# Products with V over up to 51 moving columns instead of 17 in a fused decoder kernel

### What is the reference?

```python
def _L1_xattn_ref(queries, keys, values, valid_lens, Wq, Wk, Wv, Wo):
    q = jnp.einsum('bsd,hde->bhse', queries, Wq)
    k = jnp.einsum('bsd,hde->bhse', keys, Wk)
    v = jnp.einsum('bsd,hde->bhse', values, Wv)
    scores = jnp.einsum('bhqe,bhke->bhqk', q, k) / math.sqrt(HD)
    ...
    scores = jnp.where(mask[:, None, None, :], jnp.float32(-1000000.0), scores)
    attn = jax.nn.softmax(scores, axis=-1)
    out = jnp.einsum('bhqk,bhke->bhqe', attn, v)
    out = out.transpose(0, 2, 1, 3).reshape(queries.shape[0], queries.shape[1], H * HD)
    return out @ Wo
...
x = _layernorm(x + _L1_attn_ref(x, ...), axis=-1)
x = _layernorm(x + _L1_xattn_ref(x, ctx_1024, ctx_1024, mask_B_ik0, L1_xattn_Wq, ...), axis=-1)
x = _layernorm(x + _L1_ffn_ref(x, ...), axis=-1)
```

### What does the change do?

Each matmul with V takes the columns of up to three neighbouring heads of V, from its own head on, up to the end of its half of 8 heads, and writes as many columns of the bank. The columns beyond the first 17 are products of this head's probabilities with other heads' values; the matmuls of those heads, which come later in the step, write the same columns again with their own results. Within each half the heads are taken in ascending order. Per half, six heads move 51 columns, one 34 and one 17. The number and order of the instructions, their stationary operands and their semaphores stay.

```diff
                         for quad in range(QUADS):
                             for i in range(4):
                                 head = head_at(quad, i)
-                                last = nc.tensor.matmul(bank[0:S, head * (HD + 1):(head + 1) * (HD + 1)], probsT[:, j % 2, quad, i, :],
-                                                        v_rows[:, j % 2, 0, head, :], start=True, stop=True)
+                                beyond = min(head + 3, head // HP * HP + HP)
+                                last = nc.tensor.matmul(bank[0:S, head * (HD + 1):beyond * (HD + 1)], probsT[:, j % 2, quad, i, :],
+                                                        v_rows[:, j % 2, 0, head:beyond, :].rearrange("k h e -> k (h e)"), start=True, stop=True)
                         last.then_inc(to_dve.full, 1)
```

### What does the profiler show before the change?

The page is one execution under the profiler, slowest core; times in us unless marked ns, Lnnn a source line. Parts: engine busy times, 40 slices in busy tenths (PEclk is TensorE's granted clock), DMA queues, the critical chain, the costliest instruction groups (busy, mean ns, idle before and its releaser), DMA issues. The chain is left out here.

```text
span 3092.2 us, 48875 instructions
## 1 busy us (share of the span) xinstructions
PE 2650.3 (86%) x14958; PEld 2151.0 (70%) x14958; DVE 1751.4 (57%) x3811; ACT 1244.7 (40%) x2877; POOL 387.2 (13%) x278
## 2 busy tenths in 40 slices
PE   6888888849999999999999996258888889888886
PEld 3666666549888888888888885136666666666665
DVE  1322233245666666666666665537676776767754
ACT  2333322234444444444444441225454454544543
POOL 0000000121111111111111110011121211112110
PEclk9999999879999999999999998577977878788786
DMA  5222222002232322222222223300000000000000
GB/s 145 64 65 64 64 64 58 29 24 65 73 86 77 82 76 76 76 76 76 76 76 76 76 75 101 67 4 14 16 5 14 7 16 16 5 14 7 18 8 7
DMA packets 170853, 157.93 MB, mean 51 GB/s; under 512 B 32866, under 2 KB 164460, under 8 KB 170764
## 3 DMA queue, kind: packets, MB, share of 16 engines
q1 hardware_dynamic: 166668, 153.29, 18.8%
q10 hardware_dynamic: 4096, 3.67, 0.4%
HBM read 82.44 MB, written 7.34 MB: 29 GB/s over the span
## 5 line engine op out<-in xcount | busy, mean ns | idle before, releaser
L899 PE MATMUL experts_bank<-experts_w,experts_slotsT 128*128 128x256 f32 x2048 | 480.2, 380 | 0.8 <-DMA experts_bias<-in_L_ffn_b 0.8
L899 PEld LDWEIGHTS experts_bank<-experts_w,experts_slotsT 128*128 128x128 f32 x2048 | 383.1, 190 | 52.8 <-DMA experts_bias<-in_L_ffn_b 1.2
L1043 DVE SCALAR_TENSOR_TENSOR mixed<-mixed,experts_rescale,experts_bank 112x257 f32<-112x257 f32 x512 | 234.2, 475 | 228.0 <-PE experts_bank L909 227.7
L868 PE MATMUL experts_bank<-experts_phi,x2T 128*112 128x128 f32 x2048 | 251.8, 278 | 46.0 <-DMA experts_phi<-in_L_ffn_phi 32.0
L909 PE MATMUL experts_bank<-experts_y,experts_combineT 128*112 128x257 f32 x1024 | 285.4, 384 | 3.7 <-DMA experts_y<-experts_y_mixed 1.9
L868 PEld LDWEIGHTS experts_bank<-experts_phi,x2T 128*112 128x112 f32 x2048 | 242.2, 181 | 54.4 <-issue 34.9
L879 PE MATMUL experts_bank<-experts_dispatch,X 112*128 112x128 f32 x2048 | 260.0, 278 | 3.9 <-POOL experts_dispatch L1058 3.9
L879 PEld LDWEIGHTS experts_bank<-experts_dispatch,X 112*128 112x128 f32 x2048 | 254.9, 194 | 11.5 <-POOL experts_dispatch L1058 4.2
L1058 POOL TENSOR_TENSOR experts_dispatch<-experts_dispatch,experts_factors 112x1024 f32<-112x1024 f32 x48 | 112.0, 2364 | 1030.6 <-DVE experts_factors L1017 1030.6
L1034 DVE TENSOR_TENSOR experts_y_mixed<-experts_bank,experts_bias 128x512 f32<-128x512 f32 x256 | 176.1, 688 | 114.6 <-PE experts_bank L899 101.2
L923 ACT ACTIVATE experts_slotsT<-experts_bank 128x512 f32<-128x512 f32 x256 | 152.8, 597 | 175.0 <-PE experts_bank L879 175.0
(11 more groups left out here) (310 smaller groups left out, 4452.5 us busy)
## 6 DMA issues: line engine op xcount, KB each, us to landing
experts_y<-experts_y_mixed SPq DMA_DIRECT2D x1024, 64.0 KB, 2.0
experts_w<-in_L_ffn_W SPq DMA_DIRECT2D x16, 1024.0 KB, 5.5
attn_key_scale<-in_x SPq DMA_DIRECT2D x32, 448.0 KB, 9.0
attn_ctx_rows<-in_ctx SPq DMA_DIRECT2D x8, 1500.0 KB
experts_bias<-in_L_ffn_b SPq DMA_DIRECT2D x16, 512.0 KB, 6.3
attn_bias<-in_fside_BxSxS SPq DMA_DIRECT2D x8, 656.2 KB, 19.2
short_ctx_rows<-in_ctx SPq DMA_DIRECT2D x32, 128.0 KB, 2.1
attn_x_in<-in_x SPq DMA_DIRECT2D x8, 448.0 KB, 11.1
```

Of the source, the lines that this page charges most:

```text
L868: last = nc.tensor.matmul(bank[0:S, i * SLOTS:(i + 1) * SLOTS], x2T[:, k, b * S:(b + 1) * S], phi[:, k, :], start=(k == 0), stop=(k == DC ...
L899: last = nc.tensor.matmul(bank[:, i * D:(i + 1) * D], slotsT[:, k, (2 * pair + i) % HELD, n, :], w[:, n, k, :], start=(k == 0), stop=(k == ...
L1043: nc.vector.scalar_tensor_tensor(sums, sums, rescale[:, j:j + 1], outs.banks[j % 2][0:S, 0:D + 1], ALU.mult, ALU.add).then_inc(outs.moved, 1)
```

### What were the times without the change?

| | |
|---|---|
| median of 3 runs | 3080.85 us (3069.35 to 3090.86) |
| profiled execution, its own time | 3094.24 us |
| its span | 3092.2 us |
| TensorE matmuls busy (PE) | 2650.3 us, 86% |
| TensorE weight loads busy (PEld, beside PE) | 2151.0 us, 70% |
| VectorE busy (DVE) | 1751.4 us, 57% |
| ScalarE busy (ACT) | 1244.7 us, 40% |
| mean granted TensorE clock | 0.887 |

### What was expected?

The prediction took TensorE to set much of the decoder's pace, with its clock as the lever: 38 us from blocks at full clock, adjusted for faster neighbours and VectorE's pacing to about 33 net, gave 3048 us, range 3008 to 3088.

### Did it help?

The kernel now needs 0.93% less time.

The kernel with the wide products takes 3048.74 us (median of 20 runs, 3037.32 to 3075.82) against 3078.93 us (median of 20 runs, 3069.35 to 3090.86). The ratio is 0.9907, 95% interval [0.9889, 0.9925]: 0.9% faster, some 30 us.

The account below looks back on a forecast made before the run.

Parts of the forecast that it names:

- the granted clock: Decoder products with V: stretches granted 0.54 and 0.50 may recover with more streaming; otherwise the time stays near 3080 us.
- faster by over 1%: Outcome for the whole kernel, given chance 0.48, against 0.42 for within 1% and 0.10 for slower.
- the added columns cost next to nothing: In the products with V, about 45 mean columns instead of 17 hide behind weight loads; direct cost near zero.
- the bound: Elsewhere, eight records with 128 moving columns took 1.16 us, 145 ns each at most; their loads took 0.97 us.
- The way to a slower kernel: Products with V: 27.6 more columns not hidden, 31 ns x 1024 = 32 us, clock unchanged: 3113 us; slower had 0.10.
- 38 us if all ran at the full clock: All 32 blocks of products with V at 3.32 us need 106 us, 38 less than 143.8.
- 33 us net: Whole kernel: about 33 us saved, after faster neighbouring matmuls added and VectorE's pacing of part of the low stretch counted against.
- it lies on the path: In the decoder, TensorE sets much of the pace; products with V take 143.8 us, and VectorE waited 28.8 us for them.
- the clock recovers in a step or just after it: In the decoder's blocks of products with V, more streaming may bring the clock back in or just after them.

### Why the total was right, and which steps of the prediction failed

The forecast was 3048 us and the kernel takes 3048.74 us. The reason given for it, the granted clock, holds; the terms of the sum don't, and that they add up to the right total is partly luck. The forecast took 33 us off a median of 3080.85 us; measured are 30 us off 3078.93 us. The outcome that it held likeliest, faster by over 1%, with a chance of 0.48, is not what the ratio gives: 0.93% [0.75%, 1.11%] lies just inside the 1% that had 0.42, though the interval reaches beyond.

**The main cause.** A turn of the decoder's loop has four steps, each the 16 changed matmuls of one batch, 32 records in the trace. The wide products give the decoder more of TensorE's full clock. In the two traces a turn stands at half clock for 31 us instead of 51 and takes 122.89 us instead of 129.76, with the same instructions and the same busy times of VectorE and ScalarE. The width costs nothing and saves nothing directly: a step takes 3.23 or 3.32 us at the full clock and 6.02 us at half, with 17 columns as with 51. So only the clock can have set off the difference. It is seen at the source behind the third step of a turn. With 17 columns the clock fell 4 us after the start of the step, though TensorE was busy for 3.74 of the 3.75 us up to there, and the piece of the turn up to the fourth step took 26.9 us. With 51 columns TensorE was as busy, the clock didn't fall, and that piece took 25.5 us. In all 28 turns of the four kernels with this step wide, up to 51 or 136 columns, the piece took 25.5 to 25.6 us; in all 14 turns of the two with 17 columns and nothing added it took 26.9 to 28.2 us. With the wide products in this third step alone the kernel took 0.9969 of its time before [0.9955, 0.9984], some 10 us less. That is as much as 1.4 us in seven turns, but partly by chance: in that trace other pieces moved too, the first ones of the turns by 12 us down and the last by 6 us up.

**Right: the added columns cost next to nothing.** The prediction let them hide behind the weight loads and bounded their cost from matmuls of 128 columns. The weight loads are busy for 3.22 us of a step of 3.32 us, before as after. A run with up to 136 columns confirms the bound with room to spare: 3.31 us for a step instead of 3.23. The way to a slower kernel, columns that aren't hidden, is thereby closed.

**Wrong: which work gains.** The prediction took the saving from the steps themselves, 38 us if all ran at the full clock, left their neighbours unpriced, and set 33 us net without a row for the difference. But one of the two slow steps of a turn, the second, stayed at 6.02 us; only the first went from 5.58 to 3.23 us, 2.35 us in a turn, 16 us in seven. That it lies on the path was read rightly: VectorE's wait for these products fell from 28.8 to 13.0 us. The rest came from work behind the third step (1.42 us a turn) and behind the fourth (3.14 us in the traced execution). The 2.35 and the 1.42 us make 3.8 us a turn, 26 us in seven, nearly the 30 us of the medians. The 3.14 us behind the fourth step need not be there in every run: runs of the very same kernel take from 3037.32 us at a mean clock of 0.910 to 3075.82 us at 0.898, and the traced one took 3038.18 us.

**Wrong in its form: that the clock recovers in a step or just after it.** Up to 51 columns brought no lost clock back: the second step, which begins at half clock, took 6.02 us in every turn of the loop, as before. What they did was keep a clock that was full. The third step kept it in every turn. The first step ran in 3.23 to 3.31 us in all 28 turns of the four kernels in which it was wide, with up to 34, 51 or 136 columns; but with 17 columns, too, it ran in 3.23 to 3.28 us in 9 of 21 turns of three kernels, and in 4.5 to 5.6 us in the other 12. So a fast first step went with the width in every turn seen, but didn't always need it. The piece behind the fourth step doesn't follow the width at all: with wide products in the last two steps it took 58.3 us in one turn and 62.7 us in another, and behind the narrow one, with only the first step wide, 55.9 to 57.7 us. The kernel before repeats, in the middle of its loop, one and the same turn of 129.7 us, in which the clock falls half a microsecond after the first step's start, when 8 of its 32 records have begun, so that the step's own columns can hardly be the only cause; in the kernel with all steps wide it falls 5 us after it. The likeliest reading is that a step that gets faster moves the work elsewhere against the moments at which the clock is cut, so that low stretches far away vanish, appear or move. With only the first step wide the kernel took 0.9945 of its time before, with only the last two 0.9964; the two savings, 0.55% and 0.36%, make the 0.93% of all four within the intervals.

The Trainium skill, in "TensorE: Matmul & The Clock Gate", Part 1, "The HAM clock gate", says that the clock is passed at half or in full by how busy the array has been of late, and that this is watched freely, without regard to the program's start. The traces show the two levels, 0.50 and 1.00 in short stretches, and turns of unequal length (125.8 and 130.2 us) from equal instructions fit the second point. But the busy time that the profile counts doesn't decide here: with 3.74 us of it the clock fell behind the third step of 17 columns, and with the same 3.74 us it stayed full behind that of up to 51.

**Open.** No run moved the decoder in time without changing a width, so that the far pieces follow their place in time is argued from turns of unequal length and not shown. Nor is it known why the kernel with all steps wide settles on a shorter turn than those with some. Whether columns streamed elsewhere would do the same stays open too: 17-column products with two matmuls of 221 columns behind each step made the kernel 0.8% slower [0.5%, 1.1%], but the added matmuls' own time was 0.98 to 1.79 us a step, and behind the third step the clock fell in five of seven turns, before them or just as they began.

### What carries over to other kernels?

Where small matmuls run at the pace of their weight loads, columns can be added for nothing, and they may be worth adding only to keep TensorE's clock up; look for places where the same instruction takes twice as long without a wait. Price such a change also at the work that follows each step, not at the step alone: here the third step gained nothing itself and 1.4 us behind it. In a loop, expect the low stretches to move, so compare whole turns and many runs, and don't read one piece of one turn as the effect. Time at half clock isn't the price by itself: here 20 us less of it made a turn 6.9 us shorter, where half of the 20 us would be the most.

### What did the runs show of the hardware?

- The clock fell behind a TensorE that had been busy without a gap: from the start of the third step on, with 17 columns, it was busy for 3.74 of 3.75 us, and then the granted clock was 0.51 for 3.4 us; with 51 columns it was busy for 3.74 us as well, and the clock stayed at 1.00.
- Up to 51 columns didn't bring a lost clock back within a step of 6.02 us; up to 136 columns did, in steps of 4.1 to 5.4 us in the loop's turns.
- A step with up to 136 columns, a mean of 76.5, took 3.31 us where one of 17 took 3.23 us.
- A turn with less time at half clock was not the shorter one: 27 us of a turn of 125.9 us with up to 136 columns, 31 us of 122.9 us with up to 51. There TensorE, done sooner, waited 2.77 us for VectorE instead of 0.49, and the clock fell in that wait.
